# Attention stage of a fused graph and attention kernel: where the maxima, the down products, the segment steps and the second norm's scale are computed

## Chip, cores and metric

One core of one Trainium2 chip runs the whole program. The time is device microseconds (us) of that core for one execution; the profile is one more execution, under the hardware profiler.

## What is computed

The input is 8192 rows of 512 numbers and 131072 weighted edges (source row, target row, weight), sorted by target. The reference, cut to what matters:

```python
xn = layernorm(x)
# graph part: one product, then a weighted sum of rows per target
h = xn @ Wg.T
gnn = segment_sum(edge_weight[:, None] * h[src], dst)
# mix part: attention with random features, then a two-layer MLP
a = layernorm(xn) * g1 + be1
q, k, v = split(a @ Wqkv + bqkv)                  # 8 heads of 64
feat = lambda t: exp(t @ Pmat.T - max(t @ Pmat.T)) / 16   # 256 features, a maximum per row and head
kv, k_sum = feat(k).T @ v, sum(feat(k)) + 1e-6
attn = (feat(q) @ kv) / (feat(q) . k_sum)
y = xn + attn @ Wproj + bproj
h2 = layernorm(y) * g2 + be2
mix = y + gelu(h2 @ W1 + b1) @ W2 + b2            # 512 -> 1024 -> 512
x = x + gnn + mix
# triangular feed-forward part
x = x + gelu(layernorm(x) @ tril(F1).T + c1) @ tril(F2).T + c2
```

## The kernel before

Rows are worked in 16 chunks of 512, each of four tiles of 128. The set-up (to some 200 us) loads and splits the weights; the first stage (to about 1560 us) makes the norms, q, k, v, `kv` and the rows `h`, and sorts the edges; the attention stage (about 1560 to 3750 us) is the one the change is in; the feed-forward stage ends the program. Almost every product is made as three half-precision ones: each factor is split into a high part, made by ScalarE (ACT) as it rounds, and a low part, the difference, made by VectorE (DVE). For this the weights carry a scale, which the readers of a product take out again.

**One chunk of the attention stage** is, on TensorE (PE), in this order:
- sixteen `e` products (L1690), one per tile and pair of heads, from `qTb`. DVE takes each one's maximum (L1250), once per tile turns the four to half precision (`nm16`, L1255), PE turns that (L1702) and ACT copies it to `maxT` (L764). Between the four of one tile and the next stands a down product of the chunk before (`down`, L1611, 24 matmuls), which DVE adds to the residual (`take_down`, L1217).
- eight feature steps (L1661, and L1666 which subtracts the maxima), whose results ACT turns to exponentials (L754), four attention products (L1675), their division (DVE, L1271) and turning (L1683), high part on ACT, low part on DVE.
- the projection (L1738 and, for the last k, L1744): 36 + 12 matmuls into the four banks, one per tile.
- the last down product of the chunk before; meanwhile DVE's `norm_rows`: it reads the projection out (L1196), takes mean and variance (L1192), a reciprocal root in small steps, and writes four rows `z2` (L1208).
- sixteen transposes of `z2` (L1471), in four groups; ACT makes two copies of each, scaled by g2 and shifted by be2 (L746 and L747), DVE the low part (L1311); then eight up products (L1420, 12 matmuls each), ACT's two Gelu passes and DVE's low part of each.

All `e`, feature, attention, projection, down and up products share four PSUM banks (`MMB = 4`), taken in turn in the order of a table (`MM_B`, written by `b_orders`). A product waits until the result four places ahead of it in the table has been read. So the table fixes who waits for whom.

**Segment steps.** The graph part runs beside this. GpSimd (POOL) gathers `h` rows into a ring (L643). A segment step is six matmuls (L1602) with a 0/1 mask weighted by the edges (DVE, L1164), into two banks of its own; DVE's sum (L1175) adds it to the running row, in a ring `acc` of `AR = 8` rows. 576 steps are spread over the places named in `SEG_AT`, with the counts of `SEG_FULL` (40 in a chunk; the first has none, the last 16). SP saves each row in order (`flush`): it waits for the sum, loads two numbers that say whether and where the row ends (L498, L499), stores it if so (L488), and marks it saved (L506). A sum may overwrite a place in the ring once the row that stood there is marked; in `seg_sum` on DVE that is the second of three waits (the count starts AR - 1 ahead):

```python
                hold(dve, seg_full, s + (SEG_CREDIT + 1))
                hold(dve, acc_saved, s + 1)
                hold(dve, acc_made, s + ACC_CREDIT)
```

**SP's program of a chunk** is one queue: between whole turns of the ring it issues the chunk's other transfers, each behind a wait. `store_y` (L472) waits for three of the four down results, `load_q` (L464) for the last exponential, `load_xn` (L468) for the norm's read-out, `store_y3` (L476) for the fourth down result:

```python
                f1, f2, f3 = (seg_before(count, p) // AR * AR for p in ("m2", "f7", "p"))
                flush(i, 0, f1)
                store_y(i - 1)
                flush(i, f1, f2)
                load_q(i)
                flush(i, f2, f3)
                load_xn(i)
                store_y3(i - 1)
                flush(i, f3, count)
```

**Set-up.** Products of one and two columns with the biases come first (L1445); ACT scales the q, k, v weights by g1 (L669), and the weights of the second group are turned to high parts (`w1_s`, `w2_s`, `wproj_s`; L661 and L678) and low parts (DVE, L916; one on POOL).

## Time and profile before

| | us |
|---|---|
| median of 3 runs | 4041.64 (4038.75 to 4041.88) |
| the profiled execution | 4054.4 |
| its span, first to last instruction | 4052.3 |
| TensorE busy | 3530.4 (87%) |
| VectorE busy | 2452.8 (61%) |
| GpSimd busy | 2231.6 (55%) |
| ScalarE busy | 1240.9 (31%) |
| mean granted TensorE clock | 0.938 (1 is full speed) |

Busy time counts matmuls, operations and gathers; the instructions that branch, wait or issue a transfer are not in it, so SP has no row here. The profiled execution is 12.8 us longer than the median, and its durations are the ones used.

### The profile page before, as it was taken

What the parts mean: (1) busy time and instruction counts of PE and PEld (TensorE: products, weight loads), DVE (VectorE), ACT (ScalarE), POOL (GpSimd) and SP (SyncE); (2) the same over time, 40 slices, a digit from 0 to 9 for tenths busy, and PEclk for the clock granted to TensorE, in tenths of its full rate; (3) what the DMA queues carried; (4) which work ended last, traced back from release to release, by engine and by line L of the source; (5) the groups of instructions that cost most, each with busy time, mean ns of one, the idle gap of its engine ahead of it and who ended that gap; (6) DMA issues with size and microseconds to landing.
All of it is one profiled execution on the core that took longest, in us unless ns stands there. A gap on an engine that the chain in (4) does not pass through costs nothing.

```text
span 4052.3 us, 79927 instructions
## 1 busy us (share of the span) xinstructions
PE 3530.4 (87%) x20598; PEld 1761.5 (43%) x20598; DVE 2452.8 (61%) x5425; ACT 1240.9 (31%) x2222; POOL 2231.6 (55%) x2217
## 2 busy tenths in 40 slices
PE   6299999999999998788888888888988888898899
PEld 2144455544555545344334434443443344344455
DVE  5755555455554544566666666666666666765676
ACT  0233343333333332222212122221212221222676
POOL 1217777777777777556556565565656565552000
PEclk9699999999999997899999999999999999999999
DMA  2211112111111111456556656665666565664353
GB/s 81 78 60 51 52 44 65 45 54 55 44 55 55 54 34 44 156 181 197 185 173 210 184 182 187 199 187 173 207 186 184 181 214 178 186 188 151 128 206 138
DMA packets 244412, 529.89 MB, mean 131 GB/s; under 512 B 78420, under 2 KB 78548, under 8 KB 239512
## 3 DMA queue, kind: packets, MB, share of 16 engines
q0 software_dynamic: 124928, 303.70, 26.0%
q1 hardware_dynamic: 110616, 205.18, 14.3%
q10 hardware_dynamic: 8448, 16.78, 1.2%
q14 instruction: 323, 2.65, 0.2%
q8 instruction: 97, 1.59, 0.2%
HBM read 420.83 MB, written 104.66 MB: 130 GB/s over the span
## 4 chain that ended last, share of the span: by engine, by line
PE 67%; DVE 15%; issue 11%; ACT 3%; DVEq 2%; DMA 2%; SPq 0%; POOL 0%; ACTq 0%; POOLq 0%
PE ps L1420 22%; PE ps L1602 9%; PE ps L1611 7%; PE ps L1514 6%; PE ps L1675 5%; PE ps L1738 3%; PE ps L1661 3%; PE ps L1800 3%; DVE nmax L1250 2%; PE ps L1490 1%; DVE slots L1049 1%; DVE nmax L1106 1%; PE ps L1503 1%; PE ps L1666 1%; DVE arena L1164 1%
## 5 line engine op out<-in xcount | busy, mean ns | idle before, releaser
L643 POOL DMA_INDIRECT arena<-h_d,slots x1152 | 1184.2, 1028 | 860.2 <-PE ps L1602 578.6
L635 POOL DMA_INDIRECT slots_d<-edge x1024 | 1006.5, 983 | 481.5 <-issue 334.3
L1175 DVE SCALAR_TENSOR_TENSOR arena<-arena,keep,ps 128x512 f32<-128x512 f32 x576 | 428.7, 744 | 322.0 <-PE ps L1602 249.5
L1602 PE MATMUL ps<-arena 128*64 128x512 f16 x3456 | 492.7, 404 | 44.0 <-DVE arena L1164 40.1
L1611 PE MATMUL ps<-w_s,arena 128*128 128x512 f16 x1536 | 384.9, 407 | 112.8 <-DVE nmax L1250 108.4
L1420 PE MATMUL ps<-arena 128*128 128x512 f16 x1536 | 364.5, 392 | 30.8 <-ACT arena L724 29.3
L1420 PE MATMUL ps<-arena,w_s 128*128 128x512 f16 x1536 | 356.3, 384 | 26.6 <-DVE arena L1311 26.6
L1164 DVE SCALAR_TENSOR_TENSOR arena<-lane_ids,slots 128x128 f16<-128x128 f32 x1156 | 351.7, 346 | 0.2 <-DVE slots L1323 0.2
L1611 PEld LDWEIGHTS ps<-w_s,arena 128*128 128x128 f16 x1536 | 149.8, 103 | 336.8 <-DVE nmax L1250 124.3
L1602 PEld LDWEIGHTS ps<-arena 128*64 128x64 f16 x3456 | 161.0, 113 | 287.4 <-issue 113.3
L1514 PE MATMUL ps<-arena 128*128 128x65 f32 x2048 | 263.1, 291 | 11.7 <-DVE kv L1069 11.7
L1514 PEld LDWEIGHTS ps<-arena 128*128 128x128 f32 x2048 | 254.1, 206 | 25.0 <-issue 18.0
L1311 DVE TENSOR_TENSOR arena<-arena 128x512 f16<-128x512 f32 x192 | 132.6, 691 | 194.2 <-ACT arena L747 194.1
L1420 PEld LDWEIGHTS ps<-arena 128*128 128x128 f16 x1536 | 147.9, 101 | 226.9 <-ACT arena L724 39.1
L1675 PEld LDWEIGHTS ps<-kv,arena 128*128 128x128 f32 x2048 | 235.4, 193 | 19.4 <-ACT arena L754 18.5
L1420 PEld LDWEIGHTS ps<-arena,w_s 128*128 128x128 f16 x1536 | 142.2, 99 | 232.6 <-issue 46.9
L1675 PE MATMUL ps<-kv,arena 128*128 128x65 f32 x2048 | 242.6, 277 | 0.0
L1049 DVE TENSOR_REDUCE slots<-ps 128x4 f32<-128x512 f32 x256 | 175.2, 684 | 104.0 <-PE ps L1503 99.1
L724 ACT ACTIVATE arena<-ps,nmax 128x256 f32<-128x256 f32 x512 | 196.6, 479 | 119.6 <-DVE nmax L1106 119.5
L1106 DVE TENSOR_REDUCE nmax<-ps 128x2 f32<-128x512 f32 x256 | 161.4, 682 | 108.9 <-PE ps L1490 108.9
L754 ACT ACTIVATE arena<-ps 128x512 f32<-128x512 f32 x256 | 138.6, 595 | 244.8 <-PE ps L1666 244.8
L1420 PE MATMUL ps<-arena,slots 128*128 128x512 f16 x768 | 183.6, 390 | 28.7 <-ACT arena L724 28.7
(228 smaller groups left out, 4508.6 us busy)
## 6 DMA issues: line engine op xcount, KB each, us to landing
arena<-h_d,slots POOLq DMA_INDIRECT x1152
arena<-qT_d SPq DMA_DIRECT2D x17, 1024.0 KB
arena<-xn_d SPq DMA_DIRECT2D x17, 1024.0 KB, 6.2
agg_d<-arena SPq DMA_DIRECT2D x129, 128.0 KB
arena<-in_x SPq DMA_DIRECT2D x16, 1024.0 KB
xn_d<-arena SPq DMA_DIRECT2D x16, 1024.0 KB, 4.5
qT_d<-arena SPq DMA_DIRECT2D x16, 1024.0 KB
h_d<-arena SPq DMA_DIRECT2D x16, 1024.0 KB, 4.4
```

The costliest lines, as they stand in the source:

```text
L635: pool.indirect_dma_start(out=slots_d, out_offset=bass.IndirectOffsetOnAxis(ap=addr[:, c:c + 1], axis=0), in_=rec[:, c, :], in_offset=None ...
L643: pool.indirect_dma_start(out=ring[:, gr % GS, t, :], out_offset=None, in_=h_d, in_offset=bass.IndirectOffsetOnAxis(ap=slots[:, gr * GT + ...
L724: ins = a.activation(kp[:, h % 2, t, e * NF:(e + 1) * NF], mm_bank(MM_A["e", m])[:, e * NF:(e + 1) * NF], ACT.Exp, bias=nmax[:, m, e:e + 1])
L1049: vec.tensor_reduce(pos[:, r * SORT_COLS:(r + 1) * SORT_COLS], ps[:, RANK_BANK, :].rearrange("p (b c) -> p c b", c=SORT_COLS), X, ALU.max)\
L1106: vec.tensor_reduce(nmax[:, m, :], mm_bank(MM_A["e", m]).rearrange("p (e f) -> p e f", e=2), X, ALU.max, negate=True).then_inc(max_made, 1)
L1164: last = vec.scalar_tensor_tensor(oh[:, b * SUP + t, :, :], lane_ids[:, :].unsqueeze(1).broadcast_to([P, 2, LANES]), slots[:, bass.ds(c, 1 ...
L1175: vec.scalar_tensor_tensor(acc[:, k % AR, :], acc[:, (k - 1) % AR, :], keep[:, bass.ds(s, 1)], ps[:, SEG0 + k % 2, :], ALU.mult, ALU.add). ...
L1420: ins = mm(bank, lhs[p], rhs[q], start=start and c == 0, stop=c == n - 1)
L1514: ins = mm(ps[:, KV_BANK, r * VW:(r + 1) * VW], kp[:, h % 2, t // 2 * 2 + e, f:f + P], v[:, t, 2 * h + e, :], start=t == 0, stop=t == NT - 1)
L1602: ins = mm(ps[u * LANES:(u + 1) * LANES, SEG0 + k % 2, :], oh[:, k % 2 * SUP + u, p, :], ring[:, gr % GS, k % GSUP * SUP + u, q * D:(q + 1 ...
L1611: ins = mm(bank, gT[:, p, j, t * P:(t + 1) * P], w2_s[:, q, j, :], start=j == 0 and c == 0, stop=j == JB - 1 and c == len(PARTS) - 1)
L1675: ins = mm(att_out[:, t // 2, t % 2 * 2 + e, :], qpT[h % 2][:, 2 * f + e, t * P:(t + 1) * P], kv[:, 2 * h + e, f, :], start=f == 0, stop=f ...
```

## The change

Seven things move or are added; what is computed stays the same up to rounding.
- **Maxima.** The `e` products, maxima, turns and copies of a chunk move into the up products of the chunk before, two or three behind each (`NEXT_MAX`), with a turn behind up 2, 4, 6 and 7 (`NEXT_ROW`). Those of the first chunk are made ahead of the loop. The last chunk has a table of its own, `MM_BL`.
- **Down products.** The first stands behind features 0 and 1, the second behind the first attention product, the third and fourth behind the projection. The sum of rows 2 and 3 goes into `y23` (two rows, formerly one, `y3`), so `store_y` takes two rows once two are done, and `store_y3` the other two.
- **Segment steps** stand one or two at a place, also between the projection's tiles; in the up products one and two in turn. The ring has `AR = 4` rows, and SP's four transfers move to other places among the saves.
- **z2.** Rows 0 and 1 stay on DVE (L1208), rows 2 and 3 go to ACT as a scale and a shift, which a small DVE operation makes.
- **Second norm's scale.** g2 is multiplied into `w1` in the set-up (four passes on ACT), and be2 times `w1` into `b1` (32 products of one column on PE, behind `bk` on DVE). So ACT makes one plain copy of a transposed group, and DVE the low part from PSUM; the next group waits for that low part.
- **b2** is added to the residual at the start of the next chunk, no longer in the up products.
- In the up products ACT has a maximum row to copy behind four of the Gelu pairs.

On PE, the up products. w1_s is the up weight, arena the arena of buffers (here h2T, qTb or mask), pbd the feature matrix; L1420 up, L1602 segment step. Before:

```order
L1420 MATMUL ps<-arena,w1_s 128x512 x12
L1597 REGISTER_ALU
L1598 REGISTER_ALU
L1602 MATMUL ps<-arena 64x512 x6
L1420 MATMUL ps<-arena,w1_s 128x512 x12
L1598 REGISTER_ALU
L1602 MATMUL ps<-arena 64x512 x6
L1420 MATMUL ps<-arena,w1_s 128x512 x12
```
After (L1457 up, L1663 `e` product, L1646 segment step; L1816 is the wait for the loaded q):

```order
L1457 MATMUL ps<-arena,w1_s 128x512 x12
L1816 REGISTER_ALU
L1663 MATMUL ps<-pbd,arena 128x512
L1713 REGISTER_ALU
L1663 MATMUL ps<-pbd,arena 128x512
L1641 REGISTER_ALU
L1642 REGISTER_ALU
L1646 MATMUL ps<-arena 64x512 x6
L1457 MATMUL ps<-arena,w1_s 128x512 x12
```
Two `e` products now stand behind each up product, ahead of the segment step. At a chunk's start, before, four `e` products (L1690) fill the banks and the down product (L1611) is next:

```order
L1652 ISA
L1690 MATMUL ps<-pbd,arena 128x512
L1652 REGISTER_ALU
L1690 MATMUL ps<-pbd,arena 128x512
L1652 REGISTER_ALU
L1690 MATMUL ps<-pbd,arena 128x512
L1652 REGISTER_ALU
L1690 MATMUL ps<-pbd,arena 128x512
L1652 REGISTER_ALU
L1611 MATMUL ps<-w2_s,arena 128x512 x12
```
After, a chunk starts with features (L1722, L1727), a segment step and the first down product (L1655):

```order
L1722 MATMUL ps<-arena,pbd 128x512 x6
L1724 ISA
L1727 MATMUL ps<-arena 128x512 x2
L1713 REGISTER_ALU
L1713 ISA
L1722 MATMUL ps<-arena,pbd 128x512 x6
L1727 MATMUL ps<-arena 128x512 x2
L1641 ISA
L1642 ISA
L1646 MATMUL ps<-arena 64x512 x6
L1713 REGISTER_ALU
L1655 MATMUL ps<-w2_s,arena 128x512 x12
```
The down product no longer stands behind maxima but behind the exponentials of its own chunk's first features. On DVE at the end of the norm, before, four rows of z2 (L1208), then the last down result (L1217):

```order
L995 SCALAR_TENSOR_TENSOR rstd<-half_vy,rstd 128x4
L332 REGISTER_ALU
L1208 TENSOR_SCALAR arena<-arena,mv,rstd 128x512 x4
L1213 REGISTER_ALU
L1214 REGISTER_ALU
L1217 SCALAR_TENSOR_TENSOR arena<-ps,arena 128x512
L332 REGISTER_ALU
L1175 ISA
L1175 SCALAR_TENSOR_TENSOR arena<-arena,keep,ps 128x512
```
After (L1230 the shift, L1233 two rows of z2, L1198 the segment sum, L1187 masks):

```order
L1018 SCALAR_TENSOR_TENSOR rstd<-half_vy,rstd 128x4
L341 REGISTER_ALU
L1230 SCALAR_TENSOR_TENSOR shift<-mv,rstd 128x4
L1233 TENSOR_SCALAR arena<-arena,mv,rstd 128x512 x2
L341 REGISTER_ALU
L1198 ISA
L1198 SCALAR_TENSOR_TENSOR arena<-arena,keep,ps 128x512
L1187 ISA x2
L1187 SCALAR_TENSOR_TENSOR arena<-lane_ids,slots 128x128
```
Two rows left this place, and a segment sum with its masks now stands ahead of the down results. The core of the diff:

```diff
-AR = 8
+AR = 4
...
+NEXT_MAX = (2, 2, 2, 2, 2, 3, 3, 0)
+NEXT_ROW = {2: 0, 4: 1, 6: 2, 7: 3}
...
+    mm = feature(0, 1) + down(0) + feature(2, 3) + down(1) + feature(4) + [("a", 0)] + feature(5)
+    mm += feature(6) + [("a", 1)] + feature(7) + [("a", 2), ("a", 3)] + some("proj") + down(2) + down(3)
+    for j in range(JB):
+        mm.append(("up", j))
+        if not last:
+            mm += [("e", m) for m in next_max(j)]
...
+SEG_AT = ("f1 d0 m0 f3 n0 d1 m1 f4 f5 n1 f6 f7 n2 n3 p0 p1 p2 p3 d2 d3 y h0 h1 h2 h3 u0 u1 u2 u3 u4 u5 u6 u7").split()
+SEG_FULL = (1, 1, 1, 1, 2, 1, 1, 1, 1, 2, 1, 1, 2, 2) + (1,) * 7 + (0, 1, 1, 1) + (1, 2) * (JB // 2)
+SEG_LESS = (1,) * 16 + (0,) * (5 + KB + JB)
...
             def store_y(i):
-                sp.wait_ge(y_made, i * NT + (NT - 1))
-                sp.dma_start(y_v[:, i, 0:NT - 1, :], x1[:, 0:NT - 1, :]).then_inc(y_stored, 16)
+                sp.wait_ge(y_made, i * NT + 2)
+                sp.dma_start(y_v[:, i, 0:2, :], x1[:, 0:2, :]).then_inc(y_stored, 16)
...
-                f1, f2, f3 = (seg_before(count, p) // AR * AR for p in ("m2", "f7", "p"))
+                f1, f2, f3, f4 = (seg_before(count, p) // AR * AR for p in ("m1", "f7", "d2", "y"))
...
+                flush(i, f3, f4)
                 store_y3(i - 1)
-                flush(i, f3, count)
+                flush(i, f4, count)
...
+            act.wait_ge(pe_bias, 2)
+            for k in range(KB):
+                part = raw[:, k * HID:(k + 1) * HID]
+                a.activation(part, part, ACT.Copy, scale=g2w[:, k:k + 1]).then_inc(scaled, 1)
...
+                hold(act, rows_made, i + 1)
+                for t in range(2, NT):
+                    a.activation(z2[:, t, :], x1[:, t, :], ACT.Identity, bias=shift[:, t:t + 1], scale=rstd[:, t:t + 1])\
+                        .then_inc(z2_made, 1)
...
-                    both(s, h2T[:, 0, k, :], ps[:, TR0 + k % 2, :], ACT.Identity, bias=be2c[:, k:k + 1], scale=g2c[:, k:k + 1])
+                    a.activation(h2T[:, 0, k, :], ps[:, TR0 + k % 2, :], ACT.Copy).then_inc(hi_made, 1)
...
                     hold(dve, hi_made, b_val(i, (part, k)))
+                        of = tmp_b[:, k % MMB, :] if part == "up" else ps[:, TR0 + k % 2, :]
+                        vec.tensor_tensor(to[:, 1, k, :], of, to[:, 0, k, :], ALU.subtract).then_inc(lo_made, 1)
+                        if part == "up" and not ends:
+                            for m in next_max(k):
+                                maximum_b(i + 1, m, mm_b(i, ("e", m)), bank_b(i, ("e", m)))
...
+            pe.wait_ge(loaded_w2, 80)
+            pe.wait_ge(dve_setup, 3)
+            for j in range(JB):
+                for k in range(KB):
+                    ins = mm(ps[:, 4, 16 + j:17 + j], raw[:, k * HID + j * P:k * HID + (j + 1) * P], be2c[:, k:k + 1],
+                             start=k == 0, stop=k == KB - 1)
+            ins.then_inc(pe_bias, 1)
...
-                        pe.wait_ge(hi_made, b_val(i, ("h", k - 2)))
+                        pe.wait_ge(lo_made, b_val(i, ("h", k - 2)))
```

## Rows read from the trace of the kernel before

**Rows 1.** Stretches, thirteen cycles: length, busy per engine, TensorE clock, DMA share, GB/s.

```profile
1748.33:3574.27 1825.94, 1593.60 (x9413) 731.38 (x9412) 1199.31 (x2640) 397.14 (x650) 1071.23 (x1041) 0.94 0.62 189
```

**Rows 2.** Waits of TensorE there, by releaser: us in total, times, longest.

```profile
PE ps L1611 <- DVE nmax L1250: 97.0, 39, 4.8
PE ps L1471 <- DVE arena L1208: 48.5, 13, 3.7
```

**Rows 3.** TensorE in order of time, one cycle: start, busy us, idle before.

```profile
2627.45 2.76 PE L1420 MATMUL ps<-arena,w_s 128*128 128x512 f16 x12 [1.55 <-DVE arena L1311]
...
2661.29 5.30 PE L1611 MATMUL ps<-w_s,arena 128*128 128x512 f16 x12 [4.74 <-DVE nmax L1250]
...
2667.97 2.76 PE L1611 MATMUL ps<-w_s,arena 128*128 128x512 f16 x12
2670.66 0.84 PE L1602 MATMUL ps<-arena 128*64 128x512 f16 x6
...
2703.90 0.82 PE L1661 MATMUL ps<-arena,pbd 64*128 64x512 f16 x6
...
2704.97 0.84 PE L1602 MATMUL ps<-arena 128*64 128x512 f16 x6
2705.74 3.79 PE L1675 MATMUL ps<-kv,arena 128*128 128x65 f32 x32
```

**Rows 4.** Waits of SP's queue in the thirteen cycles.

```profile
SPq L476 <- DVE arena L1217: 97.0, 13, 7.5
SPq L464 <- ACT arena L754: 78.9, 13, 7.3
SPq L333 <- DVE arena L1175: 73.0, 38, 5.2
...
SPq L468 <- DVE arena L1196: 36.7, 13, 5.0
```

**Rows 5.** VectorE in order of time, the same cycle.

```profile
2603.57 0.75 DVE L1175 SCALAR_TENSOR_TENSOR arena<-arena,keep,ps 128x512 f32<-128x512 f32 x1 [6.71 <-PE ps L1602]
...
2604.76 0.74 DVE L1175 SCALAR_TENSOR_TENSOR arena<-arena,keep,ps 128x512 f32<-128x512 f32 x1
...
2605.94 1.28 DVE L1196 SCALAR_TENSOR_TENSOR arena<-ps,arena 128x512 f32<-128x512 f32 x2
...
2617.04 0.68 DVE L1217 SCALAR_TENSOR_TENSOR arena<-ps,arena 128x512 f32<-128x512 f32 x1
...
2620.91 0.75 DVE L1175 SCALAR_TENSOR_TENSOR arena<-arena,keep,ps 128x512 f32<-128x512 f32 x1 [0.22 <-issue]
...
2660.54 2.48 DVE L1250 TENSOR_REDUCE nmax<-ps 128x2 f32<-128x512 f32 x4 [1.81 <-issue]
```

**Rows 6.** Waits of VectorE in the thirteen cycles: those put on SP's mark.

```profile
DVE arena L1175 <- SPq L506: 51.3, 28, 6.7
```

**Rows 7.** SP's marks of saved rows in that cycle: count, durations, first and last.

```profile
L506 SPq EVENT_SEMAPHORE  x16: 17/17/17, 2622.1 to 2664.7; - x16
```

**Rows 8.** VectorE in order of time, the set-up.

```profile
166.52 0.16 DVE L958 TENSOR_TENSOR bq<-bq,ps 128x4 f32<-128x4 f32 x1
...
171.52 8.76 DVE L916 SCALAR_TENSOR_TENSOR w_s<-arena,w_s 128x4096 f16<-128x4096 f32 x2 [0.15 <-DVE bias_rows L965]
```

**Rows 9.** Chain that ended last, in order of time: one-column products of the set-up.

```profile
79.98 10.82 PE ps L1445 x64
```

**Rows 10.** ScalarE in order of time, the set-up.

```profile
98.50 5.97 ACT L669 ACTIVATE arena<-arena,g1w 128x1536 f32<-128x1536 f32 x4
...
147.90 1.91 ACT L678 ACTIVATE arena<-arena 128x2048 f32<-128x2048 f32 x1 [33.95 <-DMA arena<-in_wproj]
...
156.73 1.90 ACT L661 ACTIVATE wproj_s<-arena 128x2048 f16<-128x2048 f32 x1
```

**Rows 11.** The chain again: the first and the last projection of the attention stage.

```profile
1618.58 9.60 PE ps L1738 x36
...
3702.80 7.77 PE ps L1738 x36
```

More of the change, by code:

```diff
@@ L1279, in att_low, with down_step @@
                         .then_inc(lo_made, 1)
+                def down_step(t):
+                    fill(f"d{t}")
+                    if not first:
+                        take_down(i - 1, t)
                 fill("f1")
+                if not first:
+                    add_b2(i - 1)
+                down_step(0)
+                fill("m0")
                 fill("f3")
@@ L1283, in b_chunk @@
                 fill("n0")
+                down_step(1)
+                fill("m1")
+                hold(dve, xnb_loaded, i * 16 + 16)
+                vec.tensor_tensor(xnb, xnb, brow[:, 0, :].unsqueeze(1).broadcast_to([P, NT, D]), ALU.add)\
+                    .then_inc(xb_made, 1)
                 fill("f4")
@@ L1297, in b_chunk @@
                 att_low(3)
-                fill("p")
+                for t in range(NT):
+                    fill(f"p{t}")
                 hold(dve, xb_made, i + 1)
@@ L1615, in down, with max_product, max_turn @@
                 ins.then_inc(mm_full, 1)
+            def max_product(m, bank):
+                t, h = divmod(m, PAIRS)
+                mm(bank, qTb[:, 0, h, t * P:(t + 1) * P], pbd[:, 0, :], start=True, stop=True).then_inc(mm_full, 1)
+            def max_turn(i, t):
+                pe.wait_ge(nm_made, i * NT + (t + 1))
+                if t >= 2:
+                    pe.wait_ge(mt_made, i * NT + (t - 1))
+                mm(ps[:, TR0 + t % 2, t * P:(t + 1) * P], nm16[:, t % 2, :, :].rearrange("p g r -> p (g r)"), ident16,
+                   start=True, stop=True).then_inc(mt_full, 1)
             def b_chunk(i, count):
                 first = isinstance(i, int) and i == 0
-                table = MM_B1 if first else MM_B
+                last = isinstance(i, int) and i == CHUNKS - 1
+                table = b_table(i)
                 todo = seg_plan(count)
@@ L1649, in take @@
                     us = [table[key] for key in keys]
-                    waits = dict(before(u - MMB) for u in us if u >= MMB or not first)
+                    waits = dict(before(u - MMB) for u in us)
                     for name, value in waits.items():
@@ L1746, in b_chunk @@
                     ins.then_inc(mm_full, 1)
-                if not first:
-                    down(i - 1, NT - 1, take(("down", NT - 1))[0])
+                down_step(2)
+                down_step(3)
                 fill("y")
@@ L1759, in b_chunk @@
                                              for k in range(KB)]).then_inc(mm_full, 1)
-                    fill(f"u{j}")
+                    if not last:
+                        if j == 0:
+                            pe.wait_ge(qb_loaded, i * 16 + 32)
+                        for m in next_max(j):
+                            max_product(m, take(("e", m))[0])
+                        if j in NEXT_ROW:
+                            max_turn(i + 1, NEXT_ROW[j])
+                    fill(f"u{j}")
+            pe.wait_ge(qb_loaded, 16)
+            for t in range(NT):
+                for h in range(PAIRS):
+                    m = PAIRS * t + h
+                    if m >= MMB:
+                        pe.wait_ge(max_made, CHUNKS * MS + (m + 1 - MMB))
+                    max_product(m, mm_bank(m))
+                max_turn(0, t)
             b_chunk(0, 0)
```

215 lines of the change are left out of this document (101 added, 114 removed).

## Prediction

> **What bounds the kernel now.** I read the stretches first: the middle of the program is thirteen equal cycles, one per chunk of the attention stage, 1825.94 us or 140.46 each, in which TensorE is busy 122.6 a cycle and idle 17.9 [rows 1]. Then I read what its waits in them end on: 97.0 us on the maxima of VectorE, 39 times, three per cycle, and 48.5 us on the rows of the second norm, once per cycle [rows 2]; the rest are short waits of segment steps, up products and max turns. So TensorE bounds the cycle, and its idle time comes from two chains that it can't leave: four `e` products fill the four banks and a down product waits until a maximum is taken, and the transposes wait for `z2`.
>
> The order of time shows what such a wait costs besides: the twelve down products behind the 4.74 us gap took 5.30 us, the next twelve 2.70 (start to start) [rows 3]. The granted clock of the window is 0.94 [rows 1]: behind the long gaps TensorE runs at the lower of its two levels. That is 2.6 us for this one place; with the smaller places (transposes, the first segment step and feature product behind a gap) I count 5.3 a cycle, so TensorE's own work is 122.6 - 5.3 = 117.3 us.
>
> Last I read the queue that the eye passes over. SP saves each segment row in order, and between rows it issues the four transfers of a chunk, each behind a wait of its own. Its waits for engines in the thirteen cycles are 97.0 + 78.9 + 73.0 + 36.7 = 285.6 us [rows 4]. The rest, 1540.3 us, it works or waits for its own stores: 118.5 us a cycle for 40 rows, 2.96 a row. That is as much as TensorE's 117.3. What hides it now is the ring of eight rows: rows 24 and 25 are summed at 2603.57 and 2604.76 [rows 5], and the first save after SP's stop there is at 2622.1 [rows 6], 17.8 us behind row 24's sum. VectorE isn't held: the 51.3 us put down to SP's mark [rows 7] name the last save before a sum, whereas a sum needs the save from seven rows back. I count them at zero.
>
> **The change, part by part.**
>
> Maxima behind the up products. Each of the sixteen `e` products (0.23 us, a twelfth of 2.70) and its maximum (2.48 us for four, 0.62 each [rows 5]) stays; it goes into the up phase of the chunk before. The three waits a cycle at the down products go, with their slow stretch, and the wait of the max turn. Next late there: in two up steps VectorE has two lows (0.6 each), four to six maxima, an addition and three segment steps (1.19 from sum to sum [rows 5]), about 8.1 to 9.3 us; TensorE has two products of 2.70, four to six of 0.23 and three segment steps of 0.77 (from 2704.97 to 2705.74 [rows 3]), 8.6 to 9.1. They are level, so TensorE loses little, at most at the two steps with three maxima. ACT does a Gelu pair and one copy per step and stays ahead.
>
> Two down products behind the projection. They give 10.8 us of work plus two segment steps where one down gave 5.4; the norm takes VectorE 11.1 us from its first read-out to the old place of the last down [rows 5]. Two of its four rows go to ACT, and a small operation is added; the rows are ready no sooner, VectorE is free 0.6 us sooner. That covers the 48.5 us of waits as long as the norm starts when the projection ends.
>
> Folded scale. The two `h` passes of ACT become one, and the low parts read PSUM. In before the stretch from the transposes at 2617.0 to the first up product at 2627.45 [rows 3, 5] took 10.4 us, partly at the low level; I take 8 (bounds 6 and 10.4). The price is in the set-up: 32 one-column products that wait for `bk`, which VectorE makes at 166.52 [rows 8], and ACT's chain behind them. 64 such products took 10.82 us [rows 9], so 32 take 5.4, or twice that at the low level; ACT's scale passes take 4 x 1.0 (5.97 for four of 1536 columns, here 1024 [rows 10]); its old chain, 147.90 to 158.63, is 10.7 [rows 10]. So the low parts of `w1_s` start at 166.7 + (5.4 to 10.8) + 4.0 + 10.7 = 186.8 to 192.2 instead of 171.52 [rows 8]: 15.3 to 20.7 us later, all of it ahead of the first load of x. I take 18.
>
> Even segment steps and the ring. VectorE's sum of row k now needs row k-3 saved, not k-7. In before row 28 was summed at 2620.91, ahead of the save of row 24 at 2622.1 [rows 5, 6]; with four rows it would have waited for row 25. SP now also stops behind row 3 until the second down is read out. From there rows 4 to 18 must be saved one by one before VectorE may sum row 21, and the norm stands behind row 21 on VectorE. SP does fifteen steps in 42.6 us (sixteen marks from 2622.1 to 2664.7 [rows 6]), or 15 x 2.96 = 44.4 with its transfers and loop turns; TensorE needs only some 37 for the work in between. So here SP is the bound. GpSimd's gathers come next: 1071.23 us for 1041 [rows 1], 2.06 a row, below SP's 2.96.
>
> The cycle, stretch by stretch, each from what ends it:
> last up product to the second down read out (TensorE): 9 segment steps x 0.77 + 4 features x 1.07 (2703.90 to 2704.97 [rows 3]) + 3.7 for an attention product [rows 3] + 4 x 2.70 + 1.2 for a max turn and the read-out = 26.9;
> from there to row 21 summed (SP): 44.4 + 1.2 = 45.6;
> from there to the first up product (VectorE's norm, row 22, the step behind it, the transposes): 11.1 + 1.2 + 0.8 + 8 = 21.1;
> up phase (TensorE, with handovers of 0.6): 8 x 2.70 + 16 x 0.23 + 11 x 0.77 + 0.6 = 34.4.
> Sum 128.0; I add 1.4 for work at the low level behind the new waits ahead of the projection and at the end of the norm: 129.4. Against 140.46 that is 11.1 less, x 13 = 144.
>
> The ends. From the projection of chunk 0 to that of chunk 1, 129.75 us (1618.58 [rows 11] to the start of the thirteen cycles): the projection 9.6 [rows 11], the norm 11.1 and the transposes 8 are 28.7, the up phase without segments 26 (8 x 2.70 + 16 x 0.23 + 0.6) and 2 for its lows, the way to the next projection 53.3 of TensorE's work (26.9 + 37, less the projection and what stands between its tiles, 10.6) and 6 for SP: 116, so -13.7. From the last of the thirteen to the last projection, 128.5 us [rows 1, 11]: fewer segment rows, SP hardly holds; 70 to the end of the up phase (14.5 from the projection's start to row 21, 21.1 and 34.4) + 50.5 (53.3 less the segment steps that the last chunk lacks) = 120.5, so -8. The sixteen maxima of chunk 0 and the two downs in the tail move a few us in opposite directions: nothing.
>
> Sum: -144 - 14 - 8 + 18 = **-148 us**. Against the profiled execution's own 4054.4 us (span 4052.3) that is 3906; against the median of the runs, 4041.64, which is 12.8 lower, 3894.
>
> **The rivals.**
>
> 1. The ring costs nothing: the waits and the saves fall between each other. Then a cycle is 117.3 plus some 2.5 at the transposes and 2.5 in the up phase, 122.5. 13 x 18 = 234, 20 and 8 at the ends, less 18: 3798. For it: a step without a store is quicker than the mean. Against it: SP's 118.5 plus any stop at all is over 120, and row 24 waited 17.8 us for its save. The Trainium skill (Trainium Kernel Development and Optimization, Best Practices) has double-buffering as the way to overlap DMA with compute; by that rule two rows would do and four would cost nothing, which is this rival's 3798. The rows speak against it here, since what is slow is the queue that issues the transfers.
>
> 2. The up phase becomes VectorE's: 9.3 against 9.1 has no room for the two Gelu passes and the handover between up product and low part. At 0.8 us a step a cycle is 6 longer, 135.5: -65 - 12 - 5 + 18 = -64, 3978. For it: VectorE's sum; against it: TensorE may run one step ahead, since the banks of an up product ask for the maxima of the step before last.
>
> 3. Slower: SP becomes the only bound. If its four stops last as long as now, 285.6 / 13 = 22 a cycle, and can't overlap its 118.5 plus 2.4 for the shorter loop, a cycle is 142.9: 13 x 2.4 + 18 - 12 = +37, 4079. It decides from a cycle of 140 on, and needs SP's stops not to shrink at all, though their causes come sooner relative to the rows; small.
>
> 4. Nothing to measure: the gain in the cycles is eaten by set-up and ring within 8 us.
>
> **How the numbers follow.** Forecast 0.55, rival 1 0.18, rival 2 0.13, rival 3 0.10, rival 4 0.04. Likeliest: 3894; its own range, from the bounds of the set-up (15 to 21), the transposes (6 to 10.4 a cycle) and SP's fifteen steps (42.6 to 46), is 3845 to 3940. The range that leaves out about 2 in 10 reaches into rival 1 and to rival 2: 3790 to 3985. Faster by over 0.2% (8 us, about what runs can tell apart): 0.55 + 0.18 + 0.13 = 0.86; within it 0.04; slower 0.10.
>
> **What would show it.** Right: no wait of a down product on a maximum; hardly one of the transposes on `z2`; segment rows on VectorE held by SP's saves between the second down and the norm, now truly; cycles of some 129 us; the first normalization some 18 us later. Wrong: cycles near 122 (rival 1), VectorE without gaps in the up phase and TensorE waiting there for a maximum or a mask (rival 2), SP's stops as long as before (rival 3), or a set-up that is unmoved because the scale passes find other cover.

## The result, and the profile after

The changed kernel takes 4008.21 us (median of six runs, 3996.14 to 4025.30) against 4042.31 (4038.75 to 4052.03) for the kernel before: a ratio of 0.9913, with a 95% interval of 0.9889 to 0.9938. That is faster by 34 us, a quarter of the 148 that were forecast, and outside the range, whose upper end was 3985.

The profiled execution is the quickest of the six, 3996.14 us with a span of 3994.4, and lies 12 us below the median; the profiled one of before lies 12 above its own. So the two spans differ by 57.9 us where the medians differ by 34, and what is read from the two profiles is by so much the kinder to the change. The thirteen cycles, in the view of stretches as in [rows 1]:

```profile
1745.30:3519.80 1774.50, 1603.45 (x9414) 768.55 (x9412) 1182.16 (x2626) 366.94 (x624) 1003.07 (x1039) 0.95 0.63 194
```

A cycle is 136.5 us, where it was 140.46 and 129.4 was forecast. TensorE is idle 13.2 of it (17.9 before), but its busy time did not fall to the 117.3 that was counted as its own work; it rose from 122.6 to 123.3. What TensorE waited for there, as in [rows 2] (us in total, times, longest):

```profile
PE ps L1646 <- DVE arena L1187: 75.3, 80, 3.8
PE ps L1722 <- DVE arena L1242: 31.9, 13, 3.2
PE ps L1457 <- DVE arena L1343: 18.0, 13, 1.4
PE ps L1655 <- DVE arena L1219: 16.3, 9, 2.6
```

No down product (L1655) waits for a maximum any more and no transpose for `z2`: the 97.0 and the 48.5 us of before are gone. New are 31.9 us of features (L1722) on a down result's read-out (L1242), once per cycle, and twice as much waiting of segment steps (L1646) for masks (37.1 us before).

To see where the cycle's 7 us above the forecast are, I cut it as the prediction did, at the end of the last up product, the second down's read-out, the sum of row 21 (rows are counted from 0; row 21 is the last ahead of the norm) and the first up product, from their rows in the order of time (means of the thirteen loop chunks that follow chunk 1, us; they differ by 0.1 from the cycles, which start at the projection):

| stretch | forecast | measured |
|---|---|---|
| last up product to second down read out | 26.9 | 33.6 |
| to row 21 summed | 45.6 | 46.4 |
| to the first up product | 21.1 | 21.1 |
| up phase | 34.4 | 35.3 |
| low level, not placed | 1.4 | |
| sum | 129.4 | 136.4 |

The first stretch is the miss, 6.7 of the 7 us. Of chunk 4, TensorE in order of time (start, us busy, idle before):

```profile
2101.30 0.84 PE L1646 MATMUL ps<-arena 128*64 128x512 f16 x6
...
2102.83 0.39 PE L1727 MATMUL ps<-arena 32*128 32x512 f16 x2
2106.42 1.46 PE L1722 MATMUL ps<-arena,pbd 64*128 64x512 f16 x6 [3.20 <-DVE arena L1242]
...
2109.76 7.09 PE L1736 MATMUL ps<-kv,arena 128*128 128x65 f32 x32
```

Feature 3 takes the bank of the first down product and waits 3.20 us until that has been read out. Behind the gap the next feature takes 1.46 us for 0.82 and the attention product 7.09 for 3.79. In chunk 1, which has no such gap, the same rows read:

```profile
1695.55 0.39 PE L1727 MATMUL ps<-arena 32*128 32x512 f16 x2
1695.88 0.82 PE L1722 MATMUL ps<-arena,pbd 64*128 64x512 f16 x6
...
1697.71 3.79 PE L1736 MATMUL ps<-kv,arena 128*128 128x65 f32 x32
```

The stretches view of the two (chunk 1, then chunk 4) shows the granted clock, the third number from the right: 1.00, and 0.78 where the gap is. Chunk 1's 26.39 us are the forecast's 26.9.

```profile
1683.51:1709.90 26.39, 25.29 (x163) 11.57 (x165) 15.98 (x35) 6.94 (x12) 13.68 (x14) 1.00 0.40 118
2089.46:2127.79 38.33, 34.16 (x175) 16.17 (x177) 18.45 (x39) 7.05 (x12) 18.21 (x19) 0.78 0.48 137
```

The gap was there in all thirteen, 1.4 to 3.2 us long, but the attention product behind it took 7.09 in only seven of them. So the stretch is 29 to 32 us in six chunks and 34 to 38 in seven. The six runs of the changed kernel lie 29 us apart where those of before lie 13 apart; that this is the reason is not shown, since the six of experiment 5, which have no such gap, lie 33 apart.

What VectorE did ahead of that read-out (L1242), same chunk:

```profile
2098.75 0.75 DVE L1198 SCALAR_TENSOR_TENSOR arena<-arena,keep,ps 128x512 f32<-128x512 f32 x1 [3.78 <-PE ps L1646]
...
2101.41 1.23 DVE L1249 TENSOR_TENSOR arena<-arena,brow 128x1024 f32<-128x1024 f32 x1 [1.33 <-issue]
2102.55 1.22 DVE L1250 TENSOR_TENSOR arena<-arena,brow 128x1024 f32<-128x1024 f32 x1
2104.49 0.75 DVE L1198 SCALAR_TENSOR_TENSOR arena<-arena,keep,ps 128x512 f32<-128x512 f32 x1 [0.72 <-DVE arena L1250]
...
2105.67 0.69 DVE L1242 SCALAR_TENSOR_TENSOR arena<-ps,arena 128x512 f32<-128x512 f32 x1
```

The sum of row 0 comes 3.5 us after its segment step has ended (at 2095.21, L1646), though the save it needs was marked at 2094.29; then the addition of b2 (L1249, L1250) takes 2.45 and stands ahead of the read-out. Ahead of it VectorE pauses once more for nothing that the profile shows (1.33 us here, 0.6 to 1.4 in the thirteen); this pause is gone in every chunk that has no turn ahead of it (experiments 2, 5 and 6). The 3.5 us are VectorE's loop turn, at whose end the first row of the chunk stands. The line of the loop (L1362) and the rows at another turn:

```profile
L1362 DVEq COMPARE_BRANCH  x14: 55/63/63, 1820.0 to 3593.5; - x14
```

```profile
2506.09 0.61 DVE L1187 SCALAR_TENSOR_TENSOR arena<-lane_ids,slots 128x128 f16<-128x128 f32 x2
2509.86 0.75 DVE L1198 SCALAR_TENSOR_TENSOR arena<-arena,keep,ps 128x512 f32<-128x512 f32 x1 [3.16 <-issue]
```

The branch is short and 14 in number; the idle time behind it, 3.16 us here, waits for nothing that the profile shows ("issue"). By the sequencer's own records the next instruction came 2.8 to 4.4 us after each of the thirteen branches that lead back, 3.5 in the median; in the kernel before it was 2.7 to 3.0, 2.9 in the median, ahead of the maxima.

The other changes of the forecast's terms: VectorE is now truly held by saves, nearly nine tenths of the time in rows 7 to 21: row 7 in all thirteen chunks, rows 18 to 21 in twelve, the others in three to eleven; one such row, and the waits of VectorE on SP's mark and of SP:

```profile
2816.57 0.75 DVE L1198 SCALAR_TENSOR_TENSOR arena<-arena,keep,ps 128x512 f32<-128x512 f32 x1 [4.52 <-SPq L520]
```

```profile
DVE arena L1198 <- SPq L520: 238.5, 150, 5.9
```

```profile
SPq L486 <- DVE arena L1242: 113.4, 13, 12.9
SPq L342 <- DMA agg_d<-arena: 70.7, 67, 5.4
SPq L482 <- DVE arena L1219: 37.7, 13, 6.3
SPq L342 <- DVE arena L1198: 33.6, 29, 2.4
```

SP's waits for engines are 113.4 + 37.7 + 33.6 = 184.7 us, where the four in [rows 4] were 285.6; the landings of its stores are 70.7, before 61.1.

In the stretch to the first up product TensorE is not idle:

```profile
2856.05 2.76 PE L1798 MATMUL ps<-wproj_s,arena 128*128 128x512 f16 x12
2858.84 2.76 PE L1655 MATMUL ps<-w_s,arena 128*128 128x512 f16 x12
...
2862.31 5.35 PE L1655 MATMUL ps<-w_s,arena 128*128 128x512 f16 x24
...
2868.36 2.76 PE L1655 MATMUL ps<-w_s,arena 128*128 128x512 f16 x12
...
2871.82 1.09 PE L1515 MATMUL ps<-ident,arena 128*128 128x128 f32 x8
...
2878.45 2.76 PE L1457 MATMUL ps<-arena,w_s 128*128 128x512 f16 x12 [1.38 <-DVE arena L1343]
```

From the end of the projection to the transposes (L1515) it works through two down products and three segment steps, 13.0 us from 2858.84 to 2871.82; the norm on VectorE is ready before.

The set-up, ScalarE of after, then of before, and the low parts on VectorE of after, which answer to [rows 8, 10]:

```profile
174.86 4.26 ACT L695 ACTIVATE arena<-arena,g2w 128x1024 f32<-128x1024 f32 x4 [62.90 <-PE ps L1506]
...
217.53 2.93 ACT L711 ACTIVATE arena<-arena,shift,nr 128x512 f32<-128x512 f32 x4 [27.79 <-DVE shift L1058]
```

```profile
195.45 2.93 ACT L692 ACTIVATE arena<-arena,shift,nr 128x512 f32<-128x512 f32 x4 [36.82 <-DVE shift L1035]
```

```profile
189.85 12.63 DVE L938 SCALAR_TENSOR_TENSOR w_s<-arena,w_s 128x4096 f16<-128x4096 f32 x2
```

The first normalization (L711, before L692) starts at 217.53 instead of 195.45: +22.1, where 18 was taken, bounds 15 to 21.

### The profile page after: what moved, and what is told of

It is laid out like the page before. It is cut to its first block, busy times and chain, and to the rows that moved or that the text cites. A ratio compares the mean times of both kernels' runs of the same rounds, so it can differ in the third digit from the quotient of the medians.

```text
span 3994.4 us, 80227 instructions
## 1 busy us (share of the span) xinstructions
PE 3537.0 (89%) x20662; PEld 1806.7 (45%) x20662; DVE 2435.6 (61%) x5411; ACT 1209.8 (30%) x2194; POOL 2159.8 (54%) x2217
## 4 chain that ended last, share of the span: by engine, by line
PE 47%; issue 17%; DVE 14%; SPq 8%; DMA 6%; ACT 3%; DVEq 2%; POOL 1%; ACTq 0%; POOLq 0%
PE ps L1457 17%; PE ps L1558 6%; DMA agg_d<-arena 4%; PE ps L1655 4%; PE ps L1646 4%; PE ps L1736 3%; SPq L513 3%; SPq L512 3%; PE ps L1869 3%; DVE nmax L1265 2%; PE ps L1534 1%; DVE arena L1187 1%; DVE slots L1072 1%; DMA arena<-h_d,slots 1%; DVE nmax L1129 1%
## 5 line engine op out<-in xcount | busy, mean ns | idle before, releaser
L658 POOL DMA_INDIRECT arena<-h_d,slots x1152 | 1114.8, 968 | 858.3 <-PE ps L1646 553.6
L1198 DVE SCALAR_TENSOR_TENSOR arena<-arena,keep,ps 128x512 f32<-128x512 f32 x576 | 429.1, 745 | 409.2 <-SPq L520 254.0
L1646 PE MATMUL ps<-arena 128*64 128x512 f16 x3456 | 499.3, 405 | 94.7 <-DVE arena L1187 82.1
L1457 PE MATMUL ps<-arena 128*128 128x512 f16 x1536 | 359.2, 388 | 30.5 <-ACT arena L743 29.0
L1457 PE MATMUL ps<-arena,w_s 128*128 128x512 f16 x1536 | 355.1, 382 | 23.8 <-DVE arena L1343 22.4
L1655 PE MATMUL ps<-w_s,arena 128*128 128x512 f16 x1536 | 357.2, 386 | 18.5 <-DVE arena L1219 17.3
L1187 DVE SCALAR_TENSOR_TENSOR arena<-lane_ids,slots 128x128 f16<-128x128 f32 x1156 | 353.9, 348 | 0.2 <-DVE slots L1359 0.2
L1646 PEld LDWEIGHTS ps<-arena 128*64 128x64 f16 x3456 | 159.6, 112 | 342.1 <-DVE arena L1187 138.2
L1736 PEld LDWEIGHTS ps<-kv,arena 128*128 128x128 f32 x2048 | 285.5, 227 | 24.0 <-ACT arena L773 15.8
L1736 PE MATMUL ps<-kv,arena 128*128 128x65 f32 x2048 | 293.5, 311 | 0.0
L1457 PEld LDWEIGHTS ps<-arena 128*128 128x128 f16 x1536 | 146.2, 100 | 222.7 <-ACT arena L743 38.8
L1655 PEld LDWEIGHTS ps<-w_s,arena 128*128 128x128 f16 x1536 | 143.8, 99 | 226.7 <-issue 42.7
L1457 PEld LDWEIGHTS ps<-arena,w_s 128*128 128x128 f16 x1536 | 141.2, 98 | 228.3 <-issue 41.0
L765 ACT ACTIVATE arena<-ps,b1c 128x512 f32<-128x512 f32 x128 | 88.0, 687 | 397.7 <-PE ps L1457 397.7
L1457 PE MATMUL ps<-arena,slots 128*128 128x512 f16 x768 | 178.6, 383 | 28.8 <-ACT arena L743 28.8
```

Source lines behind the costliest of these rows:

```text
L658: pool.indirect_dma_start(out=ring[:, gr % GS, t, :], out_offset=None, in_=h_d, in_offset=bass.IndirectOffsetOnAxis(ap=slots[:, gr * GT + ...
L1187: last = vec.scalar_tensor_tensor(oh[:, b * SUP + t, :, :], lane_ids[:, :].unsqueeze(1).broadcast_to([P, 2, LANES]), slots[:, bass.ds(c, 1 ...
L1198: vec.scalar_tensor_tensor(acc[:, k % AR, :], acc[:, (k - 1) % AR, :], keep[:, bass.ds(s, 1)], ps[:, SEG0 + k % 2, :], ALU.mult, ALU.add). ...
L1457: ins = mm(bank, lhs[p], rhs[q], start=start and c == 0, stop=c == n - 1)
L1646: ins = mm(ps[u * LANES:(u + 1) * LANES, SEG0 + k % 2, :], oh[:, k % 2 * SUP + u, p, :], ring[:, gr % GS, k % GSUP * SUP + u, q * D:(q + 1 ...
L1655: ins = mm(bank, gT[:, p, j, t * P:(t + 1) * P], w2_s[:, q, j, :], start=j == 0 and c == 0, stop=j == JB - 1 and c == len(PARTS) - 1)
```

## The experiments

The ratios below are to the kernel before on the same chip; the changed kernel's is 0.9913. Stretches are given in the order of the table above. The expectations give the second one only to the end of row 20's sum, 2.5 to 2.8 us less than the table's cut (43.8 there is 46.4 here), and the third from there.

**1. The addition of b2 moved to the end of the up products.**

```diff
                 fill("f1")
-                if not first:
-                    add_b2(i - 1)
                 down_step(0)
...
                             add_x(i, k // 2)
+                        if part == "up" and k == JB - 1:
+                            add_b2(i)
```

> The changed kernel with one edit: b2 is added to the residual at the end of the up products (behind the last addition of x), no longer at the start of the next chunk. Theory A (late handover): in the changed kernel VectorE's loop turn (3.3 us behind the first segment step) and this addition (2.45 us) stand ahead of the first down's read-out, so feature 3 waits 1.4 to 3.2 us for its bank, and behind that gap TensorE falls to its lower level for some 13 us in about half of the cycles; the stretch from the last up product to the second down read out is 33.1 us where TensorE's work is 26.4 to 26.9. With the addition moved the wait goes, attention product 0 takes 3.79 us in every cycle, the stretch takes about 27, and 14 cycles give 80 to 90 us: about 3920 to 3930 against a median of 4008. Theory B (SP's queue is the bound of the whole cycle): what TensorE gains there, SP's saves take back, the stretch behind it grows by as much, and the time stays within 10 us of 4008.

Measured: 3999.69 us, ratio 0.9882 (0.9850 to 0.9913): hardly anything. But theory B did not win either. The wait on the read-out went, as theory A said, and came back one place earlier:

```profile
PE ps L1645 <- DVE arena L1187: 105.2, 80, 3.9
...
PE ps L1721 <- DVE arena L1242: 0.9, 4, 0.2
```

```profile
2371.70 1.34 PE L1645 MATMUL ps<-arena 128*64 128x512 f16 x6 [2.64 <-DVE arena L1187]
2372.97 3.90 PE L1654 MATMUL ps<-w_s,arena 128*128 128x512 f16 x12
```

The addition now delays the sums of the last two rows, so the mask for a chunk's first segment step is late; TensorE waits 2.64 us there and is at the lower level behind it (3.90 us for a down product). First stretch 32.1 (33.6), the others unchanged. VectorE has no 2.45 us to give on either side of its turn: the place was wrong, the mechanism stood.

**2. VectorE's loop with two chunks a turn.**

```diff
-            with dve.Fori(B1, CHUNKS - 1) as i:
-                ch.enter(i, B_LINKS, B1)
-                b_chunk(i, SEG)
-            ch.leave(CHUNKS - B1 - 1)
+            with dve.Fori(0, (CHUNKS - 1 - B1) // 2) as j:
+                ch.enter(j, 2 * B_LINKS, 0)
+                b_chunk(j * 2 + B1, SEG)
+                b_chunk(j * 2 + (B1 + 1), SEG)
+            ch.leave((CHUNKS - B1 - 1) // 2)
```

> The changed kernel with one edit: VectorE's loop over the fourteen middle chunks makes two chunks a turn. Theory A (late handover): the 3.3 us between the first segment step of a chunk and its sum are VectorE's loop turn, so in every second chunk they shrink to under 1 us, feature 3 does not wait there and the stretch from the last up product to the second down read out takes about 27 instead of 33; seven such chunks give 35 to 45 us, about 3965. Theory B (SP's queue bounds the whole cycle): no change beyond 10 us of 4008. A third reading, in which the idle time is the wait for a saved row and not the turn, would leave it in every chunk.

Measured: 3970.48 us, ratio 0.9810 (0.9778 to 0.9842), that is 38 below the changed kernel. The first stretch alternates: 27.6 to 28.7 in the seven chunks without a turn, 31.7 to 37.9 in the six that follow one. With the b2 addition still in its place. So the turn is the cause, and the addition matters only on top of it.

**3. The kernel before with a ring of four.**

```diff
-AR = 8
+AR = 4
```

> The kernel before with one edit: the ring of running rows has four places instead of eight; SP's four stops stand at the multiples of four nearest below the same places. Theory A (the ring holds VectorE only where SP lags): some rows that stand in bursts behind SP's stops must wait for a save, a cycle is 1.5 to 4 us longer, 4065 to 4100 against 4042. Rival (the ring costs nothing): within 8 us of 4042. Theory B (SP's queue bounds the cycle as soon as the ring is four): 5 or more us a cycle, above 4110.

Measured: 4166.81 us, ratio 1.0297 (1.0263 to 1.0331): 116 us above the 4050.81 of the kernel before beside it, more than theory A's figure and as much as theory B's. But theory B's reason does not hold: SP's waits for engines in thirteen cycles grew from the 285.6 us of [rows 4] to 134.0 + 97.1 + 72.0 + 61.3 = 364.4, so SP's work is not what fills the cycle. The view of stretches (thirteen cycles) and VectorE's wait on the mark, 51.3 us in [rows 6]:

```profile
1730.60:3671.30 1940.70, 1647.33 (x9415) 744.94 (x9414) 1202.03 (x2640) 398.58 (x650) 1062.63 (x1042) 0.91 0.59 177
```

```profile
DVE arena L1175 <- SPq L506: 219.4, 136, 5.0
```

A cycle is 149.28, 8.8 longer. TensorE's clock is 0.91 for 0.94, and 4.1 of the 8.8 are busy time (1647.33 against 1593.60 in thirteen), the rest idle. The expectation had priced the holds and not the level behind them.

**4. The changed kernel with a ring of eight**, SP's four stops where they were; the masks move to a tile of the set-up, and `flush` makes single rows where a stop is no multiple of eight.

```diff
-AR = 4
+AR = 8
...
-                f1, f2, f3, f4 = (seg_before(count, p) // AR * AR for p in ("m1", "f7", "d2", "y"))
+                f1, f2, f3, f4 = (seg_before(count, p) // 4 * 4 for p in ("m1", "f7", "d2", "y"))
```

> The changed kernel with one edit: the ring of running rows has eight places again, while SP's stops stay where the changed kernel has them (the masks move to a tile of the set-up that is no longer used, to make room). Theory A (ring and handover are two separate costs): rows 7 to 21, which in the changed kernel are held by a save in nearly every cycle, are free; the stretch from the second down read out to row 21 falls from 43.8 us to TensorE's 37 to 39, the first stretch keeps its 33; 14 cycles give 60 to 95 us, about 3915 to 3950. Theory B (SP's queue bounds the cycle, whatever the ring): SP's work and its waits do not change, so the time stays within 15 us of 4008.

Measured: 3903.10 us, ratio 0.9617 (0.9562 to 0.9672). The stretches are 35.7, 39.3, 20.9 and 35.0: TensorE is busy for 37.4 of the second, which is now its own as theory A had it, and the first keeps its gap. The wait on the mark is all but gone:

```profile
DVE arena L1206 <- SPq L518: 23.7, 18, 3.6
```

Theory B falls: with SP's work and stops in place the cycle is 5.6 us shorter, and SP stands longer at its first stop (136.9 us for 113.4).

**5 and 6. VectorE's turn ahead of the first division**, with a ring of four and with a ring of eight. The body of the loop starts at `divide(0)` of one chunk and ends ahead of it in the next.

```diff
+            b_chunk(B1, SEG, (0,))
-            with dve.Fori(B1, CHUNKS - 1) as i:
+            with dve.Fori(B1, CHUNKS - 2) as i:
                 ch.enter(i, B_LINKS, B1)
-                b_chunk(i, SEG)
+                b_chunk(i, SEG, (1,))
+                b_chunk(i + 1, SEG, (0,))
...
+            b_chunk(CHUNKS - 2, SEG, (1,))
```

> The changed kernel (ring of four) with one edit: VectorE's loop over the middle chunks turns just ahead of the first division, where it waits some 5 us for attention product 0 anyway, no longer ahead of a chunk's first segment sum. Theory A, mended by the first four runs (the turn of 3.3 us on VectorE is what makes the first down's read-out or the mask late; moving the b2 addition only moved the gap to the mask): every chunk is now like those without a turn, whose first stretch took 27.6 us where those with one took 31.7 to 37.9; so 33.6 becomes 27.6, SP's stretch stays 43.8, and 13 chunks give 75 to 85 us, about 3920 to 3935. Rival (SP's saves take it back, since a cycle of 130.5 leaves SP 4 us a chunk beside its work and the landing of its stores): a cycle of 134 or more, 3970 to 4000.

> Both edits: a ring of eight places (SP's stops where the changed kernel has them) and VectorE's turn ahead of the first division. Theory A: the first stretch 35.7 becomes 27.6, the others stay 36.4, 23.7 and 35.0; the cycle is 122.7 to 123, 13 chunks give 100 to 110 us against the ring of eight alone, 3795 to 3805. Rival (SP's queue, 118.5 us of work and store landings a chunk with at least one stop, becomes the bound): a cycle of 126 or more, 3840 or more.

Measured with four: 3932.74 us, ratio 0.9696 (0.9674 to 0.9718); stretches 27.8, 47.5, 21.0, 35.4, a cycle of 131.8. Of the 5.8 us that the first stretch gains, SP's stretch takes 1.1 back. Measured with eight: 3817.58 us, ratio 0.9411 (0.9386 to 0.9437); stretches 27.7, 39.4, 20.9, 35.0, a cycle of 123.0. The version ran once more beside experiment 9:

> The version with a ring of eight and VectorE's turn ahead of the first division once more, beside the one with the fold undone, on the same chip: about 0.94 of the kernel before, a cycle of 123.

3803.41 us, ratio 0.9396 (0.9373 to 0.9420), a cycle of 122.5:

```profile
1736.90:3328.80 1591.90, 1508.88 (x9415) 717.23 (x9413) 1180.84 (x2628) 366.81 (x624) 1026.16 (x1041) 1.00 0.71 216
```

TensorE's clock is 1.00 and its work 1508.88 / 13 = 116.1 us a cycle, near the 117.3 of the prediction. What it still waits for, at most 2.6 us at a time:

```profile
PE ps L1661 <- DMA arena<-h_d,slots: 25.8, 28, 2.6
PE ps L1661 <- DVE block_ids L1195: 25.3, 46, 0.7
PE ps L1472 <- DVE arena L1355: 18.0, 13, 1.4
```

SP waits for engines only 34.3 + 15.3 + 0.4 = 50.0 us in these thirteen cycles, so its work and the landings of its stores fill 118.6 us of each, 3.9 less than the cycle: the next bound is near.

Whether the two costs simply add is not settled. By the ratios they do: alone the ring gives 3.0 points and the turn 2.2, together 5.0 to 5.2. By the cycles of the profiled executions they more than add: 5.6 and 4.7 us alone, 13.5 to 14.0 together; but the profiled execution of the changed kernel is the quickest of its six and the one of the turn alone the slowest of its six. What the profiles do show is that with the ring alone the gap at feature 3 stayed and was followed by the lower level more often (attention product 0 took 7.09 us in ten of thirteen chunks; in the version with both it took 3.79 in all).

**7. The kernel before with the folded scale alone** (the edits in the set-up, ACT's copy and VectorE's low part from PSUM, as the change has them; one of them is shown).

```diff
-                    both(s, h2T[:, 0, k, :], ps[:, TR0 + k % 2, :], ACT.Identity, bias=be2c[:, k:k + 1], scale=g2c[:, k:k + 1])
+                    a.activation(h2T[:, 0, k, :], ps[:, TR0 + k % 2, :], ACT.Copy).then_inc(hi_made, 1)
```

> The kernel before with one part of the change: g2 folded into w1 and be2 into b1 in the set-up, one copy on ACT and the low part from PSUM at the transposes. The set-up costs 9 to 18 us. Theory: the stretch from the transposes to the first up product, 10.4 us before, falls to the 6.6 that the changed kernel shows; 16 chunks give 35 to 60 us, so 4042 becomes 4000 to 4025. Rival (the gain is not on the path, since VectorE's rows and the segment steps there set it): the set-up alone is seen, 4050 to 4060.

Measured: 4060.20 us, ratio 1.0014 (0.9998 to 1.0031): no gain, as the rival had it (its 4060 is met). A cycle is 140.2:

```profile
1767.40:3590.00 1822.60, 1594.52 (x9415) 732.07 (x9413) 1200.94 (x2640) 354.32 (x598) 1063.42 (x1041) 0.94 0.63 189
```

```profile
PE ps L1615 <- DVE nmax L1247: 99.5, 39, 5.1
PE ps L1475 <- DVE arena L1205: 48.5, 13, 3.7
```

ACT's busy time falls (354.32 for 397.14), the waits on maxima and on `z2` stay. The theory that the folded scale shortens the old cycle falls.

**8. The kernel before with VectorE's turn ahead of the first division** (the edit of 5, with the maxima in the first part).

> The kernel before with one edit: VectorE's loop turns ahead of the first division instead of ahead of the sixteen maxima. In the kernel before the first maximum of a chunk waits 1.7 us for nothing that the profile shows (22.3 us, 13 times), and the first down product stands behind it. Theory (the turn is on TensorE's path there too): the first of the three waits of a down product falls by 1.7 us or more and 25 to 45 us are gained, 4000 to 4020. Rival (the turn is hidden behind TensorE's segment steps and the four banks): within 10 us of 4042.

Measured: 4020.65 us, ratio 0.9924 (0.9904 to 0.9944). The waits of down products on maxima fall from 97.0 to

```profile
PE ps L1617 <- DVE nmax L1263: 73.5, 39, 2.8
```

and the longest of them from 4.8 to 2.8 us. The cycle is 138.9, 1.6 less, which is 20 of the 34 us; the rest of the medians' difference is not placed by the one profile. This single edit of the kernel before gains about as much as the whole change.

**9. The version of 6 with the folded scale undone.**

> The version with a ring of eight and VectorE's turn ahead of the first division, with the folded scale undone: ACT scales and shifts each transposed group in two passes again, and the set-up is as in the kernel before. The set-up saves what the fold cost there, 22 us at the first normalization. Theory (in the new order TensorE runs straight through the transposes, so ACT's second pass and the longer way to the low part are on its path): the stretch from row 21 to the first up product grows from 23.4 us by 1 to 2.5, 16 chunks take back 16 to 40 us, and the time stays within 20 us of the same version with the fold. Rival (as in the old order, where the fold gave 0.3 us a cycle, the segment steps between the transposes cover it): the cycle stays at 123 and the version is 18 to 25 us faster.

Measured: 3817.14 us, ratio 0.9414 (0.9393 to 0.9436), against 0.9396 (0.9373 to 0.9420) with the fold on the same chip: no difference that these runs can tell. The cycle is 124.8 for 122.5:

```profile
1721.80:3344.70 1622.90, 1519.94 (x9414) 720.46 (x9412) 1182.10 (x2628) 407.86 (x676) 1037.76 (x1041) 0.99 0.70 212
```

The stretch to the first up product is 22.2 for 20.9, the up phase 35.5 for 34.7; the set-up is 27.9 us shorter (first normalization at 191.2 for 219.1). The fold gives back in the cycles what it costs at the start.

## Why the prediction was wrong, point by point

**The step that failed: "last up product to the second down read out (TensorE) ... 26.9".** TensorE's work there was right (26.4 in chunk 1, 27.7 with the turn elsewhere), but the stretch was put down to TensorE alone. Two things that VectorE does ahead of the first read-out were not in the sum: its loop turn, which the change moves from ahead of the maxima to ahead of a chunk's first segment sum, and the addition of b2, which the change moves behind that turn, with the pause of some 1.0 us ahead of it. Measured: 33.6 us, +6.7 a cycle, 87 in thirteen. The prediction knew the first gap's 4.74 us of before and put all of it down to the maxima; its row says "issue" for the 1.81 us ahead of them [rows 5], and I passed over that word. Experiments 2, 5, 6 and 8 show the turn.

**"I add 1.4 for work at the low level".** Mis-sized with it: TensorE's busy time was 6.0 us a cycle above the 117.3 counted as its own work, some of it inside SP's stretch; in chunk 4 the clock was 0.78 over a stretch of 38.33 us. Which gap is followed by the lower level stays open: those that were are 1.60 to 3.23 us long, those that were not 1.44 to 3.04.

**The ring and SP's saves** were right in place, kind and size: holds in rows 7 to 21, 46.4 us for a forecast of 45.6, 39.3 with a ring of eight. (In the prediction's text [rows 6] and [rows 7] stand for each other.) Rival 1 is refuted: by experiments 3 and 4 four rows cost 3.0% in the old order and the ratio falls from 0.9913 to 0.9617 without them in the new. The Trainium skill (Trainium Kernel Development and Optimization, Best Practices) names double-buffering as the way to overlap DMA with compute. The runs do not agree with rival 1's reading of it, that four rows cost nothing: in rows 7 to 21 of the version with eight places (experiment 4) SP's mark followed a row's sum by 10 to 14 us in the median, with three to six rows not yet saved, and with four places VectorE's waits hold that lag at some 7.6 us.

**Stretch to the first up product: 21.1.** Measured 21.1, but by two errors that cancel, which is luck. The transposes begin 14.4 us after row 21's sum and not 13.1, since TensorE's two down products and segment steps (13.0 us) end after the last row of `z2` is written (11.5 us after that sum), where I took the end from VectorE's norm; and from the transposes to the first up product it is 6.6, not 8. The 48.5 us of waits on `z2` did go.

**Maxima behind the up products** were right: 35.3 us for 34.4. TensorE waits there for no maximum, but 1.7 us a cycle for masks of segment steps, so little of what rival 2 asked for is seen.

**Folded scale.** The forecast took 2.4 us a cycle from it. Experiment 9 shows a cycle longer by 2.3 without it in the new order, 1.3 of them between the transposes and the first up product, and experiment 7 shows nothing in the old order. So of the 3.8 by which that piece shrank (10.4 to 6.6) the fold gives a third. The set-up was mis-sized by 4: the low parts began 18.3 us later, as taken, but took 12.63 us for 8.76. That the 18 was met is luck again: the one-column products took 13.8 us for 5.4 to 10.8, since a product with such weights leaves two records and the 64 of [rows 9] were 32 products, and since the granted clock over them was 0.50 (0.63 in [rows 9]); but they began at 161.0, 5.5 sooner than VectorE's `bk` of before.

**The ends.** First cycle -12.2 for -13.7, last -3.3 for -8; the first projection came 9.2 us later, not 18, as the first stage was shorter by some 13 in this execution than in the one of before, which nothing in the change explains.

With 7.0 a cycle the misses are 91 us in the cycles, 6 at the ends and -9 ahead of them: -148 + 88 = -60, and the spans differ by 57.9. The medians differ by only 34, as the two profiled executions lie 12 us to either side of their medians.

**Rival 3** (SP the only bound, 142.9) missed too: it needed SP's stops to stay at 22 us a cycle, and they fell to 184.7 / 13 = 14.2. What was slow was not SP alone, since experiment 5 took time away without touching its work.

## What to carry to other kernels

Where a change moves work across a loop's seam, the turn of each engine's loop is one of the operations that move: look at which instruction each engine has first behind its branch, and put the seam where that engine waits anyway. Size a ring between an engine and a queue that saves in order by the queue's lag in rows: here three to six rows stood unsaved when they were free to, and four places cost 3 points in either order. And count a gap on TensorE with the stretch behind it: in seven of thirteen chunks 1.6 to 3.2 us of waiting came with 6 to 11 us of time.

## What the runs showed of the hardware

A turn of VectorE's long loop costs 2.7 to 4.4 us between the branch and the next instruction, with the branch itself at 0.06; the turn of SP's loop over chunks cost it 2.5 to 3.2 in the median, where its short inner loop turned in 0.05 to 0.2. The Trainium skill (Runtime: NRT & Kernel Launch, Instruction fetch mechanics) has a taken branch to a target outside the small window of loaded instructions wait for a transfer of that page. The trace agrees. Among its DMA packets, those of the kind "instruction" (queue q14) show one of 8 KB that starts 1.0 to 2.6 us behind each of VectorE's thirteen branches that lead back in the changed kernel, and VectorE's next instruction follows 1.77 to 1.79 us after the start of that packet every time; behind the fourteenth branch, which leaves the loop, there is none. The second pause, ahead of b2, ends 1.7 to 2.0 us after the start of another such packet in twelve of the thirteen.

The stall goes with the length of the body: loops of 544 to 839 instruction records a turn took 2.5 to 3.5 us in the median, loops of up to 274 records 0.05 to 0.2; ScalarE's loop over the same chunks, 103 records, turned in 0.19.

The one-column products, 32 of them, took 13.8 us at a granted clock of 0.50, as much as five up products at 2.70, in 64 records whose durations in the view of their line read:

```profile
L1506 PEld LDWEIGHTS ps<-be2c,arena x64: 288/333/338, 160.9 to 174.3; 128*128 128x128 f32 x64
L1506 PE MATMUL ps<-be2c,arena x64: 344/352/352, 161.0 to 174.4; 128*128 128x1 f32 x64
```

Each stands behind a weight load of 128 x 128 of its own, 0.33 us in the median.
